# Local-attention stacks: masks copied into the score banks by ScalarE, one VectorE instruction over two banks

## The chip, the cores and the metric

The kernel runs on the eight cores of one Trainium2 chip. Each core computes one of eight batch rows of 256 tokens by itself; there is no exchange between cores. The metric is the device time in microseconds (us) of the slowest core. A core has a matrix engine (TensorE, PE in the profile; PEld is its weight load), VectorE (DVE), ScalarE (ACT), GpSimd (POOL) and SyncE (SP), which issues the DMAs here. Matrix products land in PSUM, eight banks of 512 float32 columns on 128 partitions; everything else lies in SBUF.

## The reference

The input x has shape (8, 256, 128). Three blocks are added to it: half of a stack of six layers, a memory layer, and half of the same stack again. Only the two stacks matter here; in each, per layer:

```
x = attn_layer(shift_tokens(x)) + x      # 16 heads of 64, windows of 32 tokens
x = ffn_layer(shift_tokens(x)) + x       # layer norm, 128 -> 2 x 341, a * gelu(gate), -> 128

q, k normalized per head, scaled and rotated
sim = einsum('bhwie,bhwje->bhwij', q, k2) * 8     # own window of keys and the one before: 64 keys
sim = where(mask, -max, sim);  attn = softmax(sim);  out = attn @ v2
```

The mask hides keys after the query and keys more than 32 tokens back, and in the first window the keys before the sequence. The memory layer between the stacks is a scan over the 256 tokens.

## The kernel before

The activations are kept turned, features on partitions and tokens along columns. A layer is worked on in two halves of 128 tokens, so a stack of six layers is 12 *streams* s (24 in both stacks), and s % 2 is the half. Heads come in pairs (two of 64 features on 128 partitions, e = 0 and 1) and in two *groups* u of four pairs.

Every engine runs through the same list of *slots*. In a slot three streams are in work: stream a is attended, f = a-1 ends its feed-forward layer, and p = a+1 is projected, rotated and turned. In the first slot of a stack there is only p, then a and p, in the last ones a and f, then f. Within a slot the order on each engine is written out by hand, and the engines are tied together by counting semaphores.

TensorE (lines 1000 and below) takes scores of group 0, the hidden product of f (`hidden`, L965 gate half and L968 value half), scores of group 1, the feed-forward output of f (L975), the turned probabilities of group 0 (`probs_T`, L909), projections 0 and 1 (L864), the turned probabilities of group 1, `attend` of group 0 (L926), projections 2 to 4, `attend` of group 1, the turned outputs (`out_T`, L935), projection 5, the turned queries and keys (L879), the output product (L945) and the two means of the layer norm (L956).

`scores` (L888 and L896) writes group u into columns 0 to 255 of two PSUM banks, bank_s[0] for the first head of each pair and bank_s[1] for the second. It first puts the mask there, as the product of an identity with the mask in bfloat16, 256 columns for each bank, and then adds 32 small products. Since both groups use the same columns, group 1 waits until VectorE has read group 0. The float32 products appear as two passes each, so 32 of them are 64 instructions in the rows.

VectorE takes, in a slot: `normalize` of f (L1277, L1282), maxima and subtraction of group 0 (`score_maxima` L1236, `shift_scores` L1245; each two instructions, one for each bank), `gate` of f (L1289, three chunks), maxima and subtraction of group 1, `ffn_out` of f (L1301, L1303), sums and reciprocals of both groups (`prob_sums` L1250, L1252), the rotations of p (`rotate`, L1213 and L1217), the square sums (L1225), and between them the normalization of the attention outputs (`out_norm` L1261, again two instructions, one for each bank of bank_o), and at the end the residual (L1270, L1271).

ScalarE takes the gelus of f (L1125), a table load, exponential of group 0 (`exps` L1096), copy of its turned probabilities (`probs_out` L1101), exponential of group 1, two squares of projections (`fill` L1067), copy of the probabilities of group 1, then value copy (`fill` L1060), squares, norms, and copies out of PSUM (L1090, L1106). GpSimd scales the shifted scores by the query norms (`scale_scores` L1372), adds the rotation products (`turn` L1378) and scales the keys (L1384). SyncE issues the copies of the values into windows and the weight loads of later layers.

The banks of the scores and of the outputs are also used by the scan between the stacks. The semaphore `f_full` counts six products per stream, among them the two halves of the hidden product.

Of the kernel before, what the change touches and what calls it, by code (L numbers as in the profile page):

```python
# [8 lines left out]
ACT = mybir.ActivationFunctionType  # L9
# [13 lines left out]
HALF = 128  # L23
# [78 lines left out]
def build(nc, xT, w_qkv, w_o, w_1, w_2, smalls, scales, mem_w, consts, out, stacks=STACKS):  # L102
    ctx = ExitStack()
    with ctx:
# [132 lines left out]
        bank_t = ps("bank_t", 512)  # L237
        bank_m = ps("bank_m", 512)

        bank_s = [ps("bank_s0", 512), ps("bank_s1", 512)]  # L240
        bank_o = [ps("bank_o0", 512), ps("bank_o1", 512)]

        turn_bank = [bank_t, bank_m]

# [7 lines left out]
        fq_done, fl_done, fr_done, gelu_done, pro_act = sem("fq_done"), sem("fl_done"), sem("fr_done"), sem("gelu_done"), sem("pro_act")  # L252

        xs_done, prod_done, ssq_done, clamp_done = sem("xs_done"), sem("prod_done"), sem("ssq_done"), sem("clamp_done")
        max_done, diff_done, sum_done, rsum_done, o_done = sem("max_done"), sem("diff_done"), sem("sum_done"), sem("rsum_done"), sem("o_done")
        fs_done, fm_done, fn_done, hid_done = (
            sem("fs_done"), sem("fm_done"), sem("fn_done"), sem("hid_done"))
# [571 lines left out]
        def _(pe):  # L829
# [52 lines left out]
            def scores(s, u):  # L882

                _, p, j = place(s)
                pe.wait_ge(qk_done, count(4, s, 2 * u + 1))
                wait(pe, diff_done, count(2, s, u - 1))
                for e in range(2):
                    pe.matmul(bank_s[e][:, 0:256], identb[:, :], mask[:, j, :], start=True, stop=False, skip_group_check=True)  # L888
                for c in range(GROUP_PAIRS):
                    for g in range(HALF_WINDOWS):  # L890
                        t = HALF * j + WINDOW * g
                        lo = 0 if t == 0 else WINDOW
                        for e in range(2):
                            rows = slice(64 * e, 64 * e + 64)
                            at = 64 * c + WINDOW - lo
                            last = pe.matmul(bank_s[e][32 * g:32 * g + 32, at:at + WINDOW + lo],  # L896
                                             q[rows, s % 2, GROUP_PAIRS * u + c, WINDOW * g:WINDOW * g + WINDOW],
                                             k[rows, p, GROUP_PAIRS * u + c, t - lo:t + WINDOW],
                                             start=False, stop=True, skip_group_check=True)
                last.then_inc(s_full, 1)  # L900
# [57 lines left out]
            def hidden(s):  # L958
                layer, p, j = place(s)
                if j == 0:  # L960
                    pe.wait_ge(ffn_in[p], 64 * (layer // 2 + 1))
                pe.wait_ge(fn_done, count(1, s, 0))

                for c, (c0, n) in enumerate(CHUNKS):
                    last = pe.matmul(bank_o[1][0:n, HALF * c:HALF * c + HALF], w1[:, p, FFN + c0:FFN + c0 + n], fn[:, :], start=True, stop=True)  # L965
                last.then_inc(f_full, 1)
                for c, (c0, n) in enumerate(CHUNKS):
                    last = pe.matmul(bank_o[0][0:n, HALF * c:HALF * c + HALF], w1[:, p, c0:c0 + n], fn[:, :], start=True, stop=True)  # L968
                last.then_inc(f_full, 1)

            def ffn_out(s):
                _, p, _ = place(s)
# [68 lines left out]
        def _(act):  # L1041
# [50 lines left out]
            def exps(s, u):  # L1092
# [2 lines left out]
                wait(act, sum_done, count(2, s - 1, u))  # L1095
                act.activation(prob[:, u, :], diff[:, u, :], ACT.Exp).then_inc(prob_done, 1)  # L1096

            def probs_out(s, u):
                act.wait_ge(pt_full, count(2, s, u))
                wait(act, o_full, count(2, s - 1, u))  # L1100
                act.activation(probT[:, u, :], turn_bank[u][:, :], ACT.Copy).then_inc(pt_done, 1)  # L1101

            def out_out(s, u):
                act.wait_ge(ot_full, count(2, s, u))
                wait(act, f_full, count(6, s - 2, 0))
                act.activation(oT[:, s % 2, GROUP_PAIRS * u:GROUP_PAIRS * u + GROUP_PAIRS, :],  # L1106
                               turn_bank[u][:, :].rearrange("p (c t) -> p c t", c=GROUP_PAIRS), ACT.Copy).then_inc(ot_done, 1)

            def ffn_square(s):
                act.wait_ge(f_full, count(6, s, 1))  # L1110
                act.activation(fq[:, :], bank_m[:, HALF:2 * HALF], ACT.Square).then_inc(fq_done, 1)

            def ffn_deviation(s):
                act.wait_ge(f_full, count(6, s, 2))
                act.activation(fl[:, :], bank_m[:, 256:384], ACT.Ln, bias=eps).then_inc(fl_done, 1)
                act.wait_ge(fl_done, count(1, s, 0))
                wait(act, fm_done, count(1, s - 1, 0))
                act.activation(fr[:, :], fl[:, :], ACT.Exp, scale=-0.5).then_inc(fr_done, 1)

            def gelus(s):  # L1120
                _, p, _ = place(s)
                for c, (_, n) in enumerate(CHUNKS):
                    act.wait_ge(f_full, count(6, s, 3))
                    wait(act, hid_done, count(3, s - 1, c))
                    act.activation(gl[0:n, c, :], bank_o[1][0:n, HALF * c:HALF * c + HALF], ACT.Gelu, bias=small[0:n, p, 6 + c:7 + c]).then_inc(gelu_done, 1)  # L1125

            for stack in range(stacks):
# [5 lines left out]
                for slot in slots(stack):  # L1133
# [10 lines left out]
                        fill(p, 1)  # L1144
                    if a is not None:
                        probs_out(a, 1)
                    if p is not None:
                        fill(p, 2)
                        fill(p, 3)
                        fill(p, 4)  # L1150
                        norms(p, 0)
# [19 lines left out]
        def _(dve):  # L1171
# [55 lines left out]
            def clamp(s, u):  # L1227
                dve.wait_ge(ssq_done, count(4, s, 2 * u + 1))
                dve.tensor_scalar(ssq[:, u, :, :], ssq[:, u, :, :], NORM_FLOOR, LN_SHIFT, ALU.max, ALU.mult).then_inc(clamp_done, 1)

            def score_maxima(s, u):

                dve.wait_ge(s_full, count(2, s, u))
                for e in range(2):
                    s3 = bank_s[e][:, 0:256].rearrange("p (c k) -> p c k", c=GROUP_PAIRS)
                    dve.tensor_reduce(smax[:, u, e, :], s3, AX.X, ALU.max).then_inc(max_done, 1)  # L1236

            def shift_scores(s, u):

                wait(dve, prob_done, count(2, s - 1, u))  # L1240
                d = diff[:, u, :].rearrange("p (c e k) -> p c e k", c=GROUP_PAIRS, e=2)
                for e in range(2):
                    dve.wait_ge(max_done, count(4, s, 2 * u + e))
                    s3 = bank_s[e][:, 0:256].rearrange("p (c k) -> p c k", c=GROUP_PAIRS)
                    last = dve.tensor_tensor(d[:, :, e, :], s3, smax[:, u, e, :].unsqueeze(2).to_broadcast([128, GROUP_PAIRS, 64]), ALU.subtract)  # L1245
                last.then_inc(diff_done, 1)

            def prob_sums(s, u):
                dve.wait_ge(prob_done, count(2, s, u))
# [4 lines left out]
            def out_norm(s, u):  # L1254
                dve.wait_ge(o_full, count(2, s, u))
                dve.wait_ge(rsum_done, count(2, s, u))
                wait(dve, ot_full, count(2, s - 1, u))
                for e in range(2):
                    o3 = bank_o[e][:, 0:256].rearrange("p (c d) -> p c d", c=GROUP_PAIRS)
                    r = rsum[:, u, :].rearrange("p (c e) -> p c e", e=2)[:, :, e]  # L1260
                    last = dve.tensor_tensor(o[:, u, :].rearrange("p (c e d) -> p c e d", c=GROUP_PAIRS, e=2)[:, :, e, :], o3,  # L1261
                                             r.unsqueeze(2).to_broadcast([128, GROUP_PAIRS, HEAD_DIM]), ALU.mult)
                last.then_inc(o_done, 1)

            def residual(s):

                _, _, j = place(s)
                t = HALF * j
                dve.wait_ge(f_full, count(6, s, 0))
                dve.tensor_tensor(fs[0:64, t:t + HALF], xs[0:64, t:t + HALF], bank_m[0:64, 0:HALF], ALU.add).then_inc(fs_done, 1)  # L1270
                dve.tensor_tensor(fs[64:128, t + 1:t + HALF + 1], xs[64:128, t + 1:t + HALF + 1], bank_m[64:128, 0:HALF], ALU.add)\  # L1271
                    .then_inc(fs_done, 1)

            def normalize(s):
# [3 lines left out]
                dve.wait_ge(fm_done, count(1, s, 0))  # L1278
                if j == 0:
                    dve.wait_ge(ffn_in[p], 64 * (layer // 2 + 1))  # L1280
                wait(dve, f_full, count(6, s - 1, 4))
                dve.tensor_scalar(fn[:, :], fm[:, :], small[:, p, 0:1], small[:, p, 1:2], ALU.mult, ALU.add).then_inc(fn_done, 1)  # L1282

            def gate(s):
                _, p, _ = place(s)
                for c, (_, n) in enumerate(CHUNKS):
                    dve.wait_ge(gelu_done, count(3, s, c))
                    dve.wait_ge(f_full, count(6, s, 4))
                    dve.scalar_tensor_tensor(out=hid[0:n, c, :], in0=bank_o[0][0:n, HALF * c:HALF * c + HALF], scalar=small[0:n, p, 3 + c:4 + c],  # L1289
                                             in1=gl[0:n, c, :], op0=ALU.add, op1=ALU.mult).then_inc(hid_done, 1)  # L1290

            def ffn_out(s):
                _, p, j = place(s)
                t = HALF * j
                dve.wait_ge(f_full, count(6, s, 5))
                if s % STREAMS < STREAMS - HALVES:
                    out_top, out_low = xs[0:64, t:t + HALF], xs[64:128, t + 1:t + HALF + 1]
                    dve.wait_ge(proj_full, count(6, s + 1, 5))
# [150 lines left out]
```

## Time and profile before

| | us |
|---|---|
| median of 3 runs | 897.32 |
| lowest and highest run | 895.7 and 911.14 |
| the profiled execution's own time | 896.37 |
| its span, slowest core (core 4) | 894.6 |
| spans of the eight cores | 885.4 to 894.6 |
| busy in the span: TensorE, VectorE | 749.0, 684.6 |
| busy in the span: ScalarE, GpSimd | 493.2, 341.5 |

The span runs from the first to the last instruction of a core. The first stack takes up about the first 285 us, the memory layer the stretch to about 610 us, the second stack the rest. Busy time of an engine is the time in which at least one of its instructions ran. Starts in a timeline are us from the start of the span; a row that ends in "x2" merges two instructions that follow each other, and its time is that from the start of the first to the end of the last. An entry in brackets is idle time of the engine before the instruction and what ended it; short ones are not given.

### The profile page before, as it was taken

What the parts mean: (1) busy time and instruction counts of PE and PEld (TensorE: products, weight loads), DVE (VectorE), ACT (ScalarE), POOL (GpSimd) and SP (SyncE); (2) the same over time, 40 slices, a digit from 0 to 9 for tenths busy, and PEclk for the clock granted to TensorE, in tenths of its full rate; (3) what the DMA queues carried; (4) which work ended last, traced back from release to release, by engine and by line L of the source; (5) the groups of instructions that cost most, each with busy time, mean ns of one, the idle gap of its engine ahead of it and who ended that gap; (6) DMA issues with size and microseconds to landing.
All of it is one profiled execution on the core that took longest, in us unless ns stands there. A gap on an engine that the chain in (4) does not pass through costs nothing.

```text
span 894.6 us, 24675 instructions; the slowest of 8 cores (885.4 to 894.6 us)
## 1 busy us (share of the span) xinstructions
PE 749.0 (84%) x9226; PEld 521.7 (58%) x9226; DVE 684.6 (77%) x2343; ACT 493.2 (55%) x1209; POOL 341.5 (38%) x592
## 2 busy tenths in 40 slices
PE   4799999898988668878877888877699998899997
PEld 1466666566667445556655655554366666566666
DVE  3688778788872888788888888785588888777784
ACT  2467777676763224444444444443466766667774
POOL 1454544444442633232223222220444445444440
PEclk9799999999999755555555555555899999999999
DMA  8424262526360000000000000000325362525230
GB/s 246 113 47 132 52 179 52 169 56 161 79 184 2 1 0 1 1 1 0 1 0 1 1 1 1 1 1 0 100 68 139 83 179 53 173 47 176 55 100 8
DMA packets 41855, 59.59 MB, mean 67 GB/s; under 512 B 8588, under 2 KB 27016, under 8 KB 40200
## 3 DMA queue, kind: packets, MB, share of 16 engines
q1 hardware_dynamic: 41736, 58.01, 23.7%
q8 instruction: 73, 1.20, 0.6%
q14 instruction: 46, 0.38, 0.2%
HBM read 34.26 MB, written 0.13 MB: 38 GB/s over the span
## 4 chain that ended last, share of the span: by engine, by line
DVE 27%; issue 17%; PE 10%; POOL 10%; ACT 5%; POOLq 0%; DVEq 0%
DVE poly L495 5%; PE bank_o L605 4%; DVE cap L499 4%; DVE res L528 3%; ACT root L626 3%; POOL turned L1378 3%; POOL diff L1372 3%; DVE bank_o L488 2%; PE bank_s L571 2%; PE bank_p L571 2%; DVE prod L1217 1%; DVE prod L1213 1%; DVE ssq L1225 1%; DVE fac L499 1%; DVE ke L418 1%
## 5 line engine op out<-in xcount | busy, mean ns | idle before, releaser
L605 PE MATMUL bank_o<-terms,ones 128*128 128x40 f32 x512 | 162.6, 424 | 58.8 <-POOL terms L712 43.6
L605 PEld LDWEIGHTS bank_o<-terms,ones 128*128 128x128 f32 x512 | 127.2, 312 | 113.5 <-POOL terms L712 82.2
L864 PE MATMUL bank_p<-wqkv,xs 128*128 128x512 f32 x288 | 152.0, 639 | 19.2 <-DVE prod L1217 8.8
L1378 POOL TENSOR_TENSOR turned<-prod 128x512 f32<-128x512 f32 x96 | 120.2, 1272 | 90.5 <-DVE prod L1217 90.5
L712 POOL TENSOR_TENSOR terms<-fac 128x20 f32<-128x20 f32 x254 | 56.4, 222 | 192.7 <-DVE fac L499 191.6
L633 ACT ACTIVATE w_rows<-cap,res 128x20 f32<-128x20 f32 x256 | 80.0, 313 | 83.3 <-DVE cap L499 74.0
L626 ACT ACTIVATE root<-res 128x1 f32<-128x1 f32 x256 | 51.9, 203 | 88.1 <-DVE res L528 88.1
L1372 POOL TENSOR_TENSOR diff<-diff,rnorm 128x512 f32<-128x512 f32 x48 | 50.0, 1042 | 117.2 <-DVE diff L1245 117.2
L864 PEld LDWEIGHTS bank_p<-wqkv,xs 128*128 128x128 f32 x288 | 48.2, 194 | 76.6 <-DVE prod L1217 37.2
L1384 POOL TENSOR_TENSOR turned<-turned,rnorm 128x512 f32<-128x512 f32 x48 | 50.0, 1043 | 76.3 <-ACT rnorm L1075 76.0
L1067 ACT ACTIVATE sq<-bank_p 128x512 f32<-128x512 f32 x96 | 57.3, 597 | 35.8 <-PE bank_p L864 19.8
L499 DVE SCALAR_TENSOR_TENSOR cap<-res,root 128x1 f32<-128x1 f32 x255 | 56.4, 221 | 23.2 <-ACT root L626 0.3
L1213 DVE TENSOR_TENSOR prod<-bank_p,rots 128x512 f32<-128x512 f32 x96 | 65.9, 687 | 6.3 <-ACT sq L1067 5.4
L879 PE MATMUL bank_p<-const,turned 128*128 128x128 f32 x384 | 59.2, 278 | 12.9 <-DVE prod L1217 7.5
L495 DVE TENSOR_TENSOR_SCAN poly<-w_rows,bank_o 128x40 f32<-128x40 f32 x256 | 60.5, 236 | 8.8
L1217 DVE TENSOR_TENSOR prod<-bank_p,rots 128x512 f32<-128x512 f32 x96 | 65.5, 682 | 0.0
L1225 DVE TENSOR_REDUCE ssq<-sq 128x8 f32<-128x512 f32 x96 | 61.0, 678 | 0.0
L879 PEld LDWEIGHTS bank_p<-const,turned 128*128 128x128 f32 x384 | 44.0, 142 | 20.6 <-DVE prod L1217 14.8
L488 DVE TENSOR_TENSOR bank_o<-res,carry 128x4 f32<-128x4 f32 x256 | 42.4, 166 | 12.4 <-PE bank_o L605 10.7
L528 DVE TENSOR_TENSOR_SCAN res<-w_rows,poly 128x10 f32<-128x10 f32 x256 | 46.0, 180 | 7.6
L1236 DVE TENSOR_REDUCE smax<-bank_s 128x4 f32<-128x256 f32 x96 | 36.3, 420 | 18.3 <-PE bank_s L896 16.5
L926 PEld LDWEIGHTS bank_o<-v,probT 64*32 64x32 f32 x3072 | 34.3, 106 | 26.6 <-issue 26.6
(229 smaller groups left out, 1426.1 us busy)
## 6 DMA issues: line engine op xcount, KB each, us to landing
v<-v_rows SPq DMA_DIRECT2D x360, 64.0 KB
wqkv<-in_w_qkv SPq DMA_DIRECT2D x12, 1536.0 KB, 9.6
wo<-in_w_o SPq DMA_DIRECT2D x12, 512.0 KB, 5.8
w<-in_w SPq DMA_DIRECT2D x12, 341.0 KB
scale_in<-in_scales SPq DMA_DIRECT2D x12, 128.0 KB, 5.2
w<-in_w SPq DMA_DIRECT2D x12, 128.0 KB
const<-in_consts SPq DMA_DIRECT2D x1, 706.0 KB, 6.6
w<-in_w SPq DMA_DIRECT2D x12, 42.5 KB
```

What stands on the lines that cost most here:

```text
L495: dve.tensor_tensor_scan(g.poly[:, t % 2, :], w_row, bank_o[t % 2][:, 0:ROW], 0.0, ALU.mult, ALU.add).then_inc(scan_ready, 1)
L499: return dve.scalar_tensor_tensor(out=out, in0=in0, scalar=scalar, in1=in1, op0=op0, op1=op1)
L528: dve.tensor_tensor_scan(now, w_row[:, 0:RESULTS], g.poly[:, t % 2, SLOTS - 1:ROW:SLOTS], 0.0, ALU.mult, ALU.add).then_inc(scanned, 1)
L605: pe.matmul(bank_o[t % 2][:, 0:ROW], g.ones[:, :], g.terms[:, t, :], start=True, stop=True).then_inc(coef_full, 1)
L626: act.activation(g.root[:, t % 4:t % 4 + 1], now[:, TAU_AT:TAU_AT + 1], ACT.Sqrt).then_inc(root_done, 1)
L633: act.activation(g.w_rows[:, t % (2 * STEPS), :].rearrange("p (a b) -> p a b", b=SLOTS)[:, :, 1:3], g.cap[:, 0:1].unsqueeze(2).to_broadcas ...
L864: pe.matmul(bank_p[i % 2][:, :], xs[:, HALF * j:HALF * j + HALF], wqkv[:, p, at:at + GROUP], start=True, stop=True).then_inc(proj_full, 1)
L879: last = pe.transpose(bank_p[n % 2][:, 128 * c:128 * c + 128], turned[:, n, 128 * c:128 * c + 128], ident)
L1213: dve.tensor_tensor(prod[:, n % 2, 0, :].rearrange("p (h d) -> p h d", d=HEAD_DIM), bank, c_table, ALU.mult).then_inc(prod_done, 1)
L1217: dve.tensor_tensor(prod[:, n % 2, 1, :].rearrange("p (h r d) -> p h r d", h=GROUP_HEADS, r=2), swapped, s_table, ALU.mult)\
L1372: pool.tensor_tensor(d, d, rnorm[:, s % 2, u, 0, :].unsqueeze(2).to_broadcast([128, GROUP_HEADS, 64]), ALU.mult).then_inc(scaled_done, 1)
L1378: pool.tensor_tensor(turned[:, n, :], prod[:, n % 2, 0, :], prod[:, n % 2, 1, :], ALU.add).then_inc(turned_done, 1)
```

## The change

The two score banks become one tensor of 1024 columns, `score_banks`, and the two output banks another, `out_banks`. Four things change.

1. *Masks.* ScalarE gets a new step, `fill_masks(s)`, after the copy of the probabilities of group 1 (`probs_out(a, 1)`): when VectorE has subtracted group 1 of stream s, one ACTIVATE copies the mask of stream s+1 four times, into all 1024 columns. It runs 22 times, for every stream but the last of each stack. TensorE no longer writes masks, except for the first stream of each stack, where two products of 512 columns fill both banks.
2. *Columns.* Group 1 goes to columns 256 to 511 of each bank. Its wait for VectorE's subtraction of group 0 is kept.
3. *One instruction.* Maxima, subtraction and output normalization take both banks in one VectorE instruction of 128x512 in place of two of 128x256. The subtraction now waits for the one maximum instruction of its group.
4. *Semaphores.* The hidden product's halves count in `gate_full` and `value_full`, one for each of three chunks, and `f_full` counts four per stream. The readers wait for the third chunk.

```diff
-        bank_s = [ps("bank_s0", 512), ps("bank_s1", 512)]
-        bank_o = [ps("bank_o0", 512), ps("bank_o1", 512)]
+        score_banks, out_banks = ps("bank_s", 1024), ps("bank_o", 1024)
+        bank_s = [score_banks[:, 0:512], score_banks[:, 512:1024]]
+        bank_o = [out_banks[:, 0:512], out_banks[:, 512:1024]]
...
                 pe.wait_ge(qk_done, count(4, s, 2 * u + 1))
-                wait(pe, diff_done, count(2, s, u - 1))
-                for e in range(2):
-                    pe.matmul(bank_s[e][:, 0:256], identb[:, :], mask[:, j, :], start=True, stop=False, skip_group_check=True)
+                if u:
+                    pe.wait_ge(diff_done, count(2, s, 0))
+                elif s % STREAMS == 0:
+                    wait(pe, diff_done, count(2, s - 1, 1))
+                    for e in range(2):
+                        pe.matmul(bank_s[e][:, 0:512].rearrange("p (u n) -> p u n", u=2), identb[:, :],
+                                  mask[:, j, :].unsqueeze(1).to_broadcast([128, 2, 256]), start=True, stop=False, skip_group_check=True)
+                else:
+                    pe.wait_ge(masks_done, s - s // STREAMS)
...
-                            at = 64 * c + WINDOW - lo
+                            at = 256 * u + 64 * c + WINDOW - lo
...
                 for c, (c0, n) in enumerate(CHUNKS):
-                    last = pe.matmul(bank_o[1][0:n, HALF * c:HALF * c + HALF], w1[:, p, FFN + c0:FFN + c0 + n], fn[:, :], start=True, stop=True)
-                last.then_inc(f_full, 1)
+                    pe.matmul(bank_o[1][0:n, HALF * c:HALF * c + HALF], w1[:, p, FFN + c0:FFN + c0 + n], fn[:, :], start=True, stop=True)\
+                        .then_inc(gate_full, 1)
...
+            def fill_masks(s):
+
+                act.wait_ge(diff_done, count(2, s, 1))
+                act.activation(score_banks[:, :].rearrange("p (b n) -> p b n", b=4), mask[:, (s + 1) % HALVES, :].unsqueeze(1).to_broadcast([128, 4, 256]),
+                               ACT.Copy).then_inc(masks_done, 1)
...
                         probs_out(a, 1)
+                        if (a + 1) % STREAMS:
+                            fill_masks(a)
...
+            def group_of(banks, u, width):
+
+                return banks[:, :].rearrange("p (e n) -> p e n", e=2)[:, :, width * u:width * u + 256].rearrange("p e (c k) -> p e c k", c=GROUP_PAIRS)
+
             def score_maxima(s, u):
 
                 dve.wait_ge(s_full, count(2, s, u))
-                for e in range(2):
-                    s3 = bank_s[e][:, 0:256].rearrange("p (c k) -> p c k", c=GROUP_PAIRS)
-                    dve.tensor_reduce(smax[:, u, e, :], s3, AX.X, ALU.max).then_inc(max_done, 1)
+                dve.tensor_reduce(smax[:, u, :, :], group_of(score_banks, u, 256), AX.X, ALU.max).then_inc(max_done, 1)
...
-                    dve.wait_ge(max_done, count(4, s, 2 * u + e))
-                    s3 = bank_s[e][:, 0:256].rearrange("p (c k) -> p c k", c=GROUP_PAIRS)
-                    last = dve.tensor_tensor(d[:, :, e, :], s3, smax[:, u, e, :].unsqueeze(2).to_broadcast([128, GROUP_PAIRS, 64]), ALU.subtract)
-                last.then_inc(diff_done, 1)
+                dve.wait_ge(max_done, count(2, s, u))
+                dve.tensor_tensor(diff[:, u, :].rearrange("p (c e k) -> p e c k", c=GROUP_PAIRS, e=2), group_of(score_banks, u, 256),
+                                  smax[:, u, :, :].unsqueeze(3).to_broadcast([128, 2, GROUP_PAIRS, 64]), ALU.subtract).then_inc(diff_done, 1)
...
+                dve.tensor_tensor(o[:, u, :].rearrange("p (c e d) -> p e c d", c=GROUP_PAIRS, e=2), group_of(out_banks, u, 0),
+                                  rsum[:, u, :].rearrange("p (c e) -> p e c", e=2).unsqueeze(3).to_broadcast([128, 2, GROUP_PAIRS, HEAD_DIM]), ALU.mult)\
+                    .then_inc(o_done, 1)
```

## Rows read from the trace of the kernel before

**Rows 1.** The page: its span, and the granted TensorE clock in 40 slices, in tenths.

```profile
span 894.6 us, 24675 instructions; the slowest of 8 cores (885.4 to 894.6 us)
...
PEclk9799999999999755555555555555899999999999
```

**Rows 2.** Timeline of one slot, first part: start, time, engine, line, operation, idle before.

```profile
724.88 0.83 PE L968 MATMUL bank_o<-fn,w 128*128 128x128 f32 x6
...
725.66 0.38 PE L888 MATMUL bank_s<-mask,identb 128*128 128x256 bf16 x2
...
725.82 0.86 DVE L1289 SCALAR_TENSOR_TENSOR hid<-bank_o,small,gl 128x128 f32<-128x128 f32 x3 [0.30 <-ACT gl L1125]
725.97 0.68 PEld L896 LDWEIGHTS bank_s<-k,q 64*32 64x32 f32 x64 [0.21 <-issue]
725.97 0.84 PE L896 MATMUL bank_s<-k,q 64*32 64x32 f32 x64
...
726.85 0.76 DVE L1236 TENSOR_REDUCE smax<-bank_s 128x4 f32<-128x256 f32 x2 [0.17 <-PE bank_s L896]
...
727.52 0.74 DVE L1245 TENSOR_TENSOR diff<-bank_s,smax 128x256 f32<-128x256 f32 x2
...
728.34 1.04 POOL L1372 TENSOR_TENSOR diff<-diff,rnorm 128x512 f32<-128x512 f32 x1 [1.71 <-DVE diff L1245]
...
728.70 0.60 ACT L1101 ACTIVATE probT<-bank_t 128x512 f32<-128x512 f32 x1 [0.74 <-PE bank_t L909]
...
729.42 0.63 ACT L1096 ACTIVATE prob<-diff 128x512 f32<-128x512 f32 x1
...
730.08 0.69 DVE L1250 TENSOR_REDUCE psum<-prob 128x8 f32<-128x512 f32 x1 [0.22 <-ACT prob L1096]
```

**Rows 3.** Timeline of the same slot, second part, from the rotations on.

```profile
731.04 0.69 DVE L1213 TENSOR_TENSOR prod<-bank_p,rots 128x512 f32<-128x512 f32 x1
...
731.64 0.68 DVE L1217 TENSOR_TENSOR prod<-bank_p,rots 128x512 f32<-128x512 f32 x1
...
733.54 0.60 ACT L1060 ACTIVATE v_rows<-bank_p 128x512 f32<-128x512 f32 x1 [1.48 <-PE bank_p L864]
...
734.62 0.74 DVE L1261 TENSOR_TENSOR o<-bank_o,rsum 128x256 f32<-128x256 f32 x2
734.74 0.60 ACT L1067 ACTIVATE sq<-bank_p 128x512 f32<-128x512 f32 x1 [0.59 <-DVE ssq L1225]
735.37 0.69 DVE L1213 TENSOR_TENSOR prod<-bank_p,rots 128x512 f32<-128x512 f32 x1
...
736.65 0.75 DVE L1261 TENSOR_TENSOR o<-bank_o,rsum 128x256 f32<-128x256 f32 x2
...
737.31 0.69 DVE L1213 TENSOR_TENSOR prod<-bank_p,rots 128x512 f32<-128x512 f32 x1
...
738.65 0.66 PE L879 MATMUL bank_p<-const,turned 128*128 128x128 f32 x4 [0.38 <-DVE prod L1217]
...
741.13 0.28 DVE L1270 TENSOR_TENSOR fs<-xs,bank_m 64x128 f32<-64x128 f32 x1 [0.19 <-PE bank_m L945]
```

**Rows 4.** Timeline of the slot before: gate of f and maxima of group 1.

```profile
705.25 1.06 DVE L1289 SCALAR_TENSOR_TENSOR hid<-bank_o,small,gl 128x128 f32<-128x128 f32 x3 [0.35 <-ACT gl L1125]
...
706.25 0.76 DVE L1236 TENSOR_REDUCE smax<-bank_s 128x4 f32<-128x256 f32 x2
```

**Rows 5.** VectorE's waits, 650 to 868 us: total, times, longest.

```profile
DVE smax L1236 <- PE bank_s L896: 1.4, 7, 0.3
```

**Rows 6.** Groups by form, 100 to 290 us: shapes, count, busy, mean ns, idle before.

```profile
L1225 DVE TENSOR_REDUCE ssq<-sq 128x8 f32<-128x512 f32 x32 | 20.3, 678 | 0.0
...
L1236 DVE TENSOR_REDUCE smax<-bank_s 128x4 f32<-128x256 f32 x32 | 12.1, 420 | 2.1 <-PE bank_s L896 1.7
...
L1111 ACT ACTIVATE fq<-bank_m 128x128 f32<-128x128 f32 x9 | 2.5, 277 | 4.5 <-PE bank_m L956 3.8
```

**Rows 7.** Timeline of the first attending slot of the second stack.

```profile
642.83 0.58 PE L888 MATMUL bank_s<-mask,identb 128*128 128x256 bf16 x2 [1.72 <-DVE diff L1245]
```

More of the change, by code:

```diff
@@ L254, in build @@
         xs_done, prod_done, ssq_done, clamp_done = sem("xs_done"), sem("prod_done"), sem("ssq_done"), sem("clamp_done")
+        masks_done, gate_full, value_full = sem("masks_done"), sem("gate_full"), sem("value_full")
         max_done, diff_done, sum_done, rsum_done, o_done = sem("max_done"), sem("diff_done"), sem("sum_done"), sem("rsum_done"), sem("o_done")
@@ L964, in hidden @@
                 for c, (c0, n) in enumerate(CHUNKS):
-                    last = pe.matmul(bank_o[1][0:n, HALF * c:HALF * c + HALF], w1[:, p, FFN + c0:FFN + c0 + n], fn[:, :], start=True, stop=True)
-                last.then_inc(f_full, 1)
+                    pe.matmul(bank_o[1][0:n, HALF * c:HALF * c + HALF], w1[:, p, FFN + c0:FFN + c0 + n], fn[:, :], start=True, stop=True)\
+                        .then_inc(gate_full, 1)
                 for c, (c0, n) in enumerate(CHUNKS):
-                    last = pe.matmul(bank_o[0][0:n, HALF * c:HALF * c + HALF], w1[:, p, c0:c0 + n], fn[:, :], start=True, stop=True)
-                last.then_inc(f_full, 1)
+                    pe.matmul(bank_o[0][0:n, HALF * c:HALF * c + HALF], w1[:, p, c0:c0 + n], fn[:, :], start=True, stop=True).then_inc(value_full, 1)
             def ffn_out(s):
@@ L1104, in out_out @@
                 act.wait_ge(ot_full, count(2, s, u))
-                wait(act, f_full, count(6, s - 2, 0))
+                wait(act, f_full, count(4, s - 2, 0))
                 act.activation(oT[:, s % 2, GROUP_PAIRS * u:GROUP_PAIRS * u + GROUP_PAIRS, :],
@@ L1109, in ffn_square @@
             def ffn_square(s):
-                act.wait_ge(f_full, count(6, s, 1))
+                act.wait_ge(f_full, count(4, s, 1))
                 act.activation(fq[:, :], bank_m[:, HALF:2 * HALF], ACT.Square).then_inc(fq_done, 1)
             def ffn_deviation(s):
-                act.wait_ge(f_full, count(6, s, 2))
+                act.wait_ge(f_full, count(4, s, 2))
                 act.activation(fl[:, :], bank_m[:, 256:384], ACT.Ln, bias=eps).then_inc(fl_done, 1)
@@ L1122, in gelus @@
                 for c, (_, n) in enumerate(CHUNKS):
-                    act.wait_ge(f_full, count(6, s, 3))
+                    act.wait_ge(gate_full, count(3, s, 2))
                     wait(act, hid_done, count(3, s - 1, c))
@@ L1229, in clamp @@
                 dve.tensor_scalar(ssq[:, u, :, :], ssq[:, u, :, :], NORM_FLOOR, LN_SHIFT, ALU.max, ALU.mult).then_inc(clamp_done, 1)
+            def group_of(banks, u, width):
+                return banks[:, :].rearrange("p (e n) -> p e n", e=2)[:, :, width * u:width * u + 256].rearrange("p e (c k) -> p e c k", c=GROUP_PAIRS)
             def score_maxima(s, u):
                 dve.wait_ge(s_full, count(2, s, u))
-                for e in range(2):
-                    s3 = bank_s[e][:, 0:256].rearrange("p (c k) -> p c k", c=GROUP_PAIRS)
-                    dve.tensor_reduce(smax[:, u, e, :], s3, AX.X, ALU.max).then_inc(max_done, 1)
+                dve.tensor_reduce(smax[:, u, :, :], group_of(score_banks, u, 256), AX.X, ALU.max).then_inc(max_done, 1)
             def shift_scores(s, u):
                 wait(dve, prob_done, count(2, s - 1, u))
-                d = diff[:, u, :].rearrange("p (c e k) -> p c e k", c=GROUP_PAIRS, e=2)
-                for e in range(2):
-                    dve.wait_ge(max_done, count(4, s, 2 * u + e))
-                    s3 = bank_s[e][:, 0:256].rearrange("p (c k) -> p c k", c=GROUP_PAIRS)
-                    last = dve.tensor_tensor(d[:, :, e, :], s3, smax[:, u, e, :].unsqueeze(2).to_broadcast([128, GROUP_PAIRS, 64]), ALU.subtract)
-                last.then_inc(diff_done, 1)
+                dve.wait_ge(max_done, count(2, s, u))
+                dve.tensor_tensor(diff[:, u, :].rearrange("p (c e k) -> p e c k", c=GROUP_PAIRS, e=2), group_of(score_banks, u, 256),
+                                  smax[:, u, :, :].unsqueeze(3).to_broadcast([128, 2, GROUP_PAIRS, 64]), ALU.subtract).then_inc(diff_done, 1)
             def prob_sums(s, u):
@@ L1257, in out_norm @@
                 wait(dve, ot_full, count(2, s - 1, u))
[L1258 to L1263, printed above, removed]
+                dve.tensor_tensor(o[:, u, :].rearrange("p (c e d) -> p e c d", c=GROUP_PAIRS, e=2), group_of(out_banks, u, 0),
+                                  rsum[:, u, :].rearrange("p (c e) -> p e c", e=2).unsqueeze(3).to_broadcast([128, 2, GROUP_PAIRS, HEAD_DIM]), ALU.mult)\
+                    .then_inc(o_done, 1)
             def residual(s):
@@ L1268, in residual @@
                 t = HALF * j
-                dve.wait_ge(f_full, count(6, s, 0))
+                dve.wait_ge(f_full, count(4, s, 0))
                 dve.tensor_tensor(fs[0:64, t:t + HALF], xs[0:64, t:t + HALF], bank_m[0:64, 0:HALF], ALU.add).then_inc(fs_done, 1)
@@ L1280, in normalize @@
                     dve.wait_ge(ffn_in[p], 64 * (layer // 2 + 1))
-                wait(dve, f_full, count(6, s - 1, 4))
+                wait(dve, value_full, count(3, s - 1, 2))
                 dve.tensor_scalar(fn[:, :], fm[:, :], small[:, p, 0:1], small[:, p, 1:2], ALU.mult, ALU.add).then_inc(fn_done, 1)
@@ L1287, in gate @@
                     dve.wait_ge(gelu_done, count(3, s, c))
-                    dve.wait_ge(f_full, count(6, s, 4))
+                    dve.wait_ge(value_full, count(3, s, 2))
                     dve.scalar_tensor_tensor(out=hid[0:n, c, :], in0=bank_o[0][0:n, HALF * c:HALF * c + HALF], scalar=small[0:n, p, 3 + c:4 + c],
@@ L1294, in ffn_out @@
                 t = HALF * j
-                dve.wait_ge(f_full, count(6, s, 5))
+                dve.wait_ge(f_full, count(4, s, 3))
                 if s % STREAMS < STREAMS - HALVES:
```

## The prediction

> **What bounds the kernel now.** I read the page first: the span of the profiled core is 894.6 us, TensorE's granted clock is at or near full in both stacks and about half between them [rows 1]. The change touches only the stacks, so the scan between them (about 300 to 600 us) is left alone. The questions for the stacks are which chain carries one slot to the next and whether the edited instructions lie on it. The timeline of one slot answers this. A slot attends stream a, ends the feed-forward of a-1 and projects a+1; the steady ones are 20.6 us apart (`hid` at 705.25 and 725.82 [rows 2, 4]) and there are 22 (11 in each stack) that hold both an attention and a feed-forward.
>
> In the timeline the reader is to see a relay. The value products end at 725.71 and `hid` runs 725.82 to 726.68; then VectorE waits 0.17 for the scores of group 1, which end at 726.81 because they stand behind the two mask products in TensorE's queue. Maxima and subtraction of group 1 follow (726.85 and 727.52, done 728.26), GpSimd scales for 1.04 us, the exponential of group 1 starts at 729.42 and the sum at 730.08 [rows 2]. The rotations start only at 731.04, behind that sum and its reciprocal, and from there VectorE has next to no gap until the last square sums [rows 3]. So a later or earlier subtraction of group 1 moves the rotations, the projections behind them and the transposes. The loop closes over the output product, the residual at 741.13, the layer norm and the next hidden product.
>
> Two neighbours limit what can be won. ScalarE's own branch (copy of the turned probabilities, 728.70 to 729.30) ends only 0.12 before the exponential [rows 2]; since an instruction can start a little before its forerunner on the engine ends (VectorE's maxima do, by 0.06 [rows 4]), I cap a gain there at 0.2 per slot. And rotation 2 (735.37) waits for a square that ended at 735.34, not for the first normalization of the outputs at 734.62 [rows 3].
>
> **Mask products of group 1.** Two products of 0.38 us together leave TensorE's queue. The score products begin 0.31 behind the first mask product (725.97 against 725.66) [rows 2]. Without it they can begin when the value products end, near 725.7, and end near 726.5, before `hid` does at 726.68. They still wait for the subtraction of group 0: the other columns take no wait away. VectorE then starts the maxima right behind `hid`, as it does in the slot at 706.25, 0.06 before `hid` ends [rows 4]. In ten slots of stack two it waited seven times for these scores, 1.4 us in all, 0.2 each [rows 5]; with the 0.06 of overlap that is 0.26, cut to the cap of 0.2. Seven tenths of 22 slots are 15, so 3.0 us. In the other seven the gap is too short to be listed as a wait; I take 0.15 for six and nothing for the one like [rows 4], 0.9 us. Term: **3.9 us**. Ends: nothing (the scores stay late for another reason) and 22 times 0.26, 5.7.
>
> **Mask products of group 0.** They end before the scores, and the hidden product and the maxima of group 0 wait for the normalized `fn`, not for the scores; nothing is gained. The cover is the layer norm ahead; if it were gone, 0.3 a slot would be at stake. In the first slot of each stack the two products grow from 256 to 512 columns, and those of group 1 (0.58 us there [rows 7]) vanish. The columns are the same in number, the one before and the other after the first subtraction, so I take zero, with 0.5 us either way for each stack.
>
> **The copy of the masks.** No ScalarE write into PSUM is in the trace. A 128x512 ACTIVATE takes 0.60 us [rows 3], a 128x128 one 0.28 [rows 6], so 0.83 ns a column: 128x1024 is 1.03 us. That is the lower end. The upper: four pieces of 256 columns, each paying the start again, 4 x (0.28 + 0.11) = 1.56 us. I take 1.03, since it is one instruction of a plain pattern. It stands behind the copy of the second probabilities, where ScalarE is idle 1.48 us until the value copy at 733.54 [rows 3]. The value copy ends at 734.14 and the next square starts at 734.74; the projection that waits for its bank runs in between, so of these 0.60 I count half as free: both ends are hidden, up to 1.78 us. Queued behind it are the value copy and two squares. Its own wait, the subtraction of group 1, ended 4 us earlier; TensorE's new wait for it comes some 10 us later. No DMA is added, and nothing on SP's or GpSimd's queue is passed. Cost: zero, 22 times.
>
> **One VectorE instruction for two.** A 128x256 maximum takes 0.42, a pair 0.67 start to next start, since the second starts before the first ends; 128x512 forms take 0.69 with starts 0.60 apart [rows 2, 3, 6]. Instructions over two banks with these patterns are not in the trace; the rotations are nearest (PSUM source, 512 columns, three free dimensions), so I take 0.69. *Maxima and subtraction of group 1*: before, 726.85 to 728.26, 1.41. After, the subtraction waits for the whole maximum: 0.69 + 0.03 (the distance of such a wait: square sum ends 735.34, rotation starts 735.37) + 0.69 = 1.41. No gain. *Group 0's* pair lies in front of `hid`, which waits for the products anyway; the merge is hidden there, 0.3 us of cover. *Output normalization, group 0*: hidden by the square [rows 3]. *Group 1*: 736.65 to 737.31 is 0.66, becomes 0.60, and rotation 3, the transposes at 738.65, the output product and the residual at 741.13 are behind it [rows 3]. 0.07 x 22 = **1.5 us**. Ends: nothing, and 0.13 a slot if the pair really costs the 0.74 that its row shows, 2.9 us. In the last slot of a stack both normalizations are exposed, 4 x 0.07 = **0.3 us**.
>
> Here a rule speaks for another size. The row: two maxima of 0.42 occupy 0.67, so the start of one is mostly under the end of the other. The Trainium skill, "VectorE: DVE Perf Modes", section "The DRAIN you can't avoid", says that the next operation does not start until the pipeline has emptied, and advises fewer operations. By that rule the pair would occupy 0.84 and each merge save 0.15; the trace does not agree.
>
> **Semaphores.** The counts of the hidden products are split in two semaphores; gelu and gate still wait for all three chunks. Zero.
>
> **Sum.** 3.9 + 1.5 + 0.3 = 5.7 us. The profiled execution took 896.37 us, 1.8 more than its span; 896.37 - 5.7 = 890.7. The median of the runs is 897.32, 0.9 above it, the lowest 895.7; I forecast **891**.
>
> **The rivals.**
> 1. *The scores are not sooner*: what holds group 1's scores is the 0.21 us of issue gap ahead of their first weight load [rows 2], and it stays behind the value products. Then only the merges count: 896.4 - 1.8 = 894.6. For it: the gap is there behind both kinds of product. Against: the load still begins sooner by the mask's time. Chance 0.2.
> 2. *The merged instructions are dear* (slower). Crossing a bank in the pattern restarts the instruction, so each takes 2 x 0.42 = 0.84. Place: between `hid` and the rotations. Maxima, wait, subtraction: 1.71 against 1.41, 0.30 lost; normalization of group 1: 0.76 to the next start against 0.66, 0.10 lost; less the 0.2 of the mask products: 0.2 x 22 = 4.4 slower, 901. It decides from a duration D with 2D + 0.03 - 1.41 + D - 0.08 - 0.66 = 0.2, so D = 0.77. Against: the rotations' three dimensions cost nothing extra. Chance 0.12.
> 3. *Each merge saves a whole start*, 0.42 + 0.42 - 0.69 = 0.15, with three on the path, and 0.2 from the masks: 0.65 x 22 = 14.3, 882. Speaks against it: the 0.67 of the pairs. Chance 0.07. (The skill's rule above would give this.)
> 4. *The copy does not fit*: it takes over 1.78 us. Each 0.1 beyond costs up to 2.2 us; at 2.1 us that is 7.0 lost, against 5.7 won: 898. Chance 0.03.
> 5. *TensorE's clock falls.* It loses 0.76 us of work in 20.6. At the low clock the mask pair took 0.58 rather than 0.38 [rows 2, 7]; half the work of a slot at that rate would put it tens of us up, over 920. In the stacks' slices the granted clock stays at nine tenths or more with gaps of TensorE bigger than this one [rows 1]. Chance 0.03.
>
> **Numbers.** The forecast case has 0.55. Its own range runs from 886.8 (5.7 + 2.9 + 1.0 for the starts) to 894. Rival 1 lies at 894.6 and repeats scatter by about 1 us, rival 2 partly below 900, so the range is 885 to 899; what is outside is rival 3, most of 5 and a part of 2. Two per cent, which is 18 us and about what a measurement tells from no change, is reached by no case but the clock's or a far dearer copy: faster 0.03, same 0.93, slower 0.04.
>
> **What would show it.** Right: maxima of group 1 starting 0.05 before `hid` ends, in every slot; merged instructions of 0.68 to 0.70; the mask copy about 1.0 us, followed by idle time of ScalarE before the value copy; slots 20.3 to 20.4 apart. Wrong: maxima still waiting for scores (rival 1), merged rows near 0.84 (rival 2), the exponential of group 1 held by the probability copy with no change of the slot (the cap was too kind), a value copy that waits for nothing (rival 4), or a granted clock under 1 in the slots. The point I trust least is that 0.2 at the exponential travels through the whole loop: a second chain just behind it, such as GpSimd's turns, would swallow it, and the result would be near rival 1's.

## The result and the profile after

The changed kernel takes 891.1 us in the median of four runs (889.93 to 892.83), against a median of 896.68 for the kernel before. One execution of the kernel before, at 911.14, ran in a slower state of the chip, which lifts this median (896.05 without it) and is left out of the ratio on record: 0.9952, with an interval from 0.9937 to 0.9967. So the change is faster by half a per cent, clear of the scatter, far inside 2%. The ratio makes it about 4.3 us, with an interval from 3.0 to 5.6; the distance of the medians as they stand, 5.6, is at the far end. The forecast was 891, a gain of 5.7. The profiled execution of the changed kernel took 892.83 us, the slowest of its four; its span is 891.0 on core 3. Of the kernel before, the profiled execution took 896.37 with 894.6 on core 4. So the two profiled executions differ by 3.5 us.

The page of the changed kernel, its span and the granted TensorE clock in 40 slices:

```profile
span 891.0 us, 24369 instructions; the slowest of 8 cores (886.0 to 891.0 us)
...
PEclk9999999998999755555555555555899999999999
```

The slices of the stacks stand at nine tenths or more except for two. The tenth, at eight, holds the stalled slot that is taken up below; the 29th, at eight too, holds the start of the second stack and is at eight in [rows 1] as well. So nothing shows the clock falling for the missing mask products.

Next the same slot as [rows 2], from the timeline of the changed kernel. Line numbers moved: L976 is the value half of the hidden product, L904 the score products, L1300 `hid`, L1253 the maxima, L1259 the subtraction, L1383 GpSimd's scaling, L1114 the copy of the turned probabilities, L1103 the exponential, L1264 the sum. Starts are us from the start of each span, so only distances compare.

```profile
724.84 0.83 PE L976 MATMUL bank_o<-fn,w 128*128 128x128 f32 x6
...
725.60 0.68 PEld L904 LDWEIGHTS bank_s<-k,q 64*32 64x32 f32 x64 [0.15 <-issue]
725.60 0.84 PE L904 MATMUL bank_s<-k,q 64*32 64x32 f32 x64
725.78 0.86 DVE L1300 SCALAR_TENSOR_TENSOR hid<-bank_o,small,gl 128x128 f32<-128x128 f32 x3 [0.36 <-ACT gl L1138]
...
726.56 0.68 DVE L1253 TENSOR_REDUCE smax<-bank_s 128x8 f32<-128x512 f32 x1
...
727.34 0.69 DVE L1259 TENSOR_TENSOR diff<-bank_s,smax 128x512 f32<-128x512 f32 x1
...
728.11 1.04 POOL L1383 TENSOR_TENSOR diff<-diff,rnorm 128x512 f32<-128x512 f32 x1 [1.57 <-DVE diff L1259]
...
728.67 0.60 ACT L1114 ACTIVATE probT<-bank_t 128x512 f32<-128x512 f32 x1 [0.74 <-PE bank_t L917]
...
729.19 0.63 ACT L1103 ACTIVATE prob<-diff 128x512 f32<-128x512 f32 x1
...
729.85 0.69 DVE L1264 TENSOR_REDUCE psum<-prob 128x8 f32<-128x512 f32 x1 [0.22 <-ACT prob L1103]
```

The reader is to see three things. The score products start at 725.60, 0.07 before the value products end at 725.67; there is no mask pair between. The scores end at 726.44, before `hid` does at 726.64, and the maxima start at 726.56, 0.08 ahead of the end of `hid`. And behind the maximum, which ends at 727.24, VectorE stands still for 0.10 before the subtraction at 727.34.

The second part of that slot answers to [rows 3]. L1108 is the new copy of the masks, L1067 the value copy, L1272 the output normalization, L1228 a rotation, L881 the transposes, L1244 the clamp of the square sums, L1281 the residual; the last row is the `hid` of the next slot.

```profile
730.80 0.69 DVE L1228 TENSOR_TENSOR prod<-bank_p,rots 128x512 f32<-128x512 f32 x1
...
731.72 1.04 ACT L1108 ACTIVATE bank_s<-mask 128x1024 f32<-128x1024 bf16 x1
...
733.31 0.60 ACT L1067 ACTIVATE v_rows<-bank_p 128x512 f32<-128x512 f32 x1 [0.55 <-PE bank_p L866]
...
735.13 0.69 DVE L1228 TENSOR_TENSOR prod<-bank_p,rots 128x512 f32<-128x512 f32 x1
...
736.41 0.68 DVE L1272 TENSOR_TENSOR o<-bank_o,rsum 128x512 f32<-128x512 f32 x1
...
737.01 0.68 DVE L1228 TENSOR_TENSOR prod<-bank_p,rots 128x512 f32<-128x512 f32 x1
...
738.35 0.66 PE L881 MATMUL bank_p<-const,turned 128*128 128x128 f32 x4 [0.31 <-DVE prod L1232]
...
739.51 1.19 DVE L1244 TENSOR_SCALAR ssq<-ssq 128x16 f32<-128x16 f32 x1
...
740.83 0.28 DVE L1281 TENSOR_TENSOR fs<-xs,bank_m 64x128 f32<-64x128 f32 x1
...
746.18 0.86 DVE L1300 SCALAR_TENSOR_TENSOR hid<-bank_o,small,gl 128x128 f32<-128x128 f32 x3 [0.43 <-ACT gl L1138]
```

The mask copy runs 731.72 to 732.76, and ScalarE then still idles 0.55 before the value copy at 733.31, which waits for the same projection as before. The second normalization (736.41) is followed by rotation 3 0.60 later, where [rows 3] have 0.66. The groups by form of the changed kernel give the merged instructions over a stretch of the second stack (columns as in [rows 6]), and one line for the mask copy gives shortest, median and longest in ns:

```profile
L1272 DVE TENSOR_TENSOR o<-bank_o,rsum 128x512 f32<-128x512 f32 x22 | 15.0, 681 | 0.5 <-PE bank_o L934 0.5
L1259 DVE TENSOR_TENSOR diff<-bank_s,smax 128x512 f32<-128x512 f32 x20 | 13.8, 692 | 2.1
...
L1253 DVE TENSOR_REDUCE smax<-bank_s 128x8 f32<-128x512 f32 x20 | 13.6, 680 | 0.3 <-PE bank_s L904 0.3
```

```profile
L1108 ACT ACTIVATE bank_s<-mask x22: 1037/1037/1038, 38.4 to 854.6; 128x1024 f32<-128x1024 bf16 x22
```

### The profile page after: what moved, and what is told of

Read it like the earlier page. It is cut to its first block, busy times and chain, and to the rows that moved or that the text cites. A ratio compares the mean times of both kernels' runs of the same rounds, so it can differ in the third digit from the quotient of the medians.

```text
span 891.0 us, 24369 instructions; the slowest of 8 cores (886.0 to 891.0 us)
## 1 busy us (share of the span) xinstructions
PE 738.9 (83%) x9134; PEld 515.3 (58%) x9134; DVE 677.5 (76%) x2199; ACT 512.8 (58%) x1231; POOL 341.5 (38%) x592
## 4 chain that ended last, share of the span: by engine, by line
DVE 26%; issue 18%; POOL 10%; PE 10%; ACT 5%; POOLq 0%; DVEq 0%
DVE poly L497 5%; PE bank_o L607 4%; DVE cap L501 4%; POOL turned L1389 3%; DVE res L530 3%; ACT root L628 3%; POOL diff L1383 3%; DVE bank_o L490 3%; PE bank_s L573 2%; PE bank_p L573 2%; DVE ssq L1240 1%; DVE prod L1228 1%; DVE prod L1232 1%; DVE fac L501 1%; POOL turned L1395 1%
## 5 line engine op out<-in xcount | busy, mean ns | idle before, releaser
L1383 POOL TENSOR_TENSOR diff<-diff,rnorm 128x512 f32<-128x512 f32 x48 | 50.0, 1042 | 111.7 <-DVE diff L1259 111.7
L1228 DVE TENSOR_TENSOR prod<-bank_p,rots 128x512 f32<-128x512 f32 x96 | 65.8, 686 | 9.1 <-ACT sq L1074 6.7
L881 PE MATMUL bank_p<-const,turned 128*128 128x128 f32 x384 | 59.7, 280 | 11.4 <-DVE prod L1232 6.0
L881 PEld LDWEIGHTS bank_p<-const,turned 128*128 128x128 f32 x384 | 44.4, 143 | 18.9 <-DVE prod L1232 13.1
L1288 DVE TENSOR_TENSOR fm<-bank_m,fr 128x128 f32<-128x128 f32 x24 | 7.0, 292 | 53.8 <-ACT fr L1131 53.8
```

Of the source, the lines that this page charges most:

```text
L881: last = pe.transpose(bank_p[n % 2][:, 128 * c:128 * c + 128], turned[:, n, 128 * c:128 * c + 128], ident)
L1228: dve.tensor_tensor(prod[:, n % 2, 0, :].rearrange("p (h d) -> p h d", d=HEAD_DIM), bank, c_table, ALU.mult).then_inc(prod_done, 1)
L1383: pool.tensor_tensor(d, d, rnorm[:, s % 2, u, 0, :].unsqueeze(2).to_broadcast([128, GROUP_HEADS, 64]), ALU.mult).then_inc(scaled_done, 1)
```

## What was not tried

No further kernel was run, so nothing below rests on an experiment. It rests on the timed runs and on two traces, in which the same slot comes back 22 times. Four edits would separate what the traces leave joined, and they are what a reader with the chip should run first: masks back on TensorE with the merged VectorE instructions kept; masks on ScalarE with all VectorE pairs kept; only maxima and subtraction as pairs again; only the output normalization as pairs. By the table below, the first should keep about 0.3 us of the gain, from the last slots, and the fourth should lose 22 x 0.06 = 1.3 us of it and these 0.3. The third is the one I could not call: it wins 1.3 us if the subtraction alone sets the exponential, and nothing if the copy of the probabilities stands in its way. All of these are estimates. That the copy by ScalarE is free is seen only from where it lies, not from a kernel with a longer copy.

## Where the time came from

A slot without a stall is measured from one `hid` to the next. Before, it is 20.57 from 705.25 to 725.82 [rows 2, 4], and 20.65 from there to the first of these rows of the timeline before:

```profile
746.47 0.86 DVE L1289 SCALAR_TENSOR_TENSOR hid<-bank_o,small,gl 128x128 f32<-128x128 f32 x3 [0.34 <-ACT gl L1125]
...
767.33 0.86 DVE L1289 SCALAR_TENSOR_TENSOR hid<-bank_o,small,gl 128x128 f32<-128x128 f32 x3 [0.30 <-ACT gl L1125]
```

After, the slot above lasts 20.40, from 725.78 to 746.18, against the 20.65 of the same stream. That is 0.25, and it can be laid out along the chain, each distance from the two timelines of that slot:

| from start to start | before | after | |
|---|---|---|---|
| `hid` to maxima of group 1 | 1.03 | 0.78 | -0.25 |
| maxima to subtraction | 0.67 | 0.78 | +0.11 |
| subtraction to GpSimd's scaling | 0.82 | 0.77 | -0.05 |
| scaling to exponential | 1.08 | 1.08 | 0 |
| exponential to first rotation | 1.62 | 1.61 | -0.01 |
| second normalization to rotation 3 | 0.66 | 0.60 | -0.06 |
| everything else in the slot | | | 0.01 |

The masks gain 0.25 at the head. The merged maxima and subtraction give back 0.06: from the start of the maxima to the end of the subtraction it was 1.41 before and is 0.78 + 0.69 = 1.47 now. The merged normalization gains 0.06. Net 0.25.

This is the profiled core of each kernel, and it is not like all others. In the trace of the kernel before, cores 0, 2, 4 and 6 start these maxima 1.02 or 1.03 behind `hid` (medians over the slots without a stall), but cores 1, 3, 5 and 7 start them at 0.93 or 0.94. Core 1 in this slot (starts from its own span):

```profile
723.08 0.86 DVE L1289 SCALAR_TENSOR_TENSOR hid<-bank_o,small,gl 128x128 f32<-128x128 f32 x3 [0.40 <-ACT gl L1125]
...
724.01 0.76 DVE L1236 TENSOR_REDUCE smax<-bank_s 128x4 f32<-128x256 f32 x2
```

After the change all eight cores have 0.78 or 0.79. The slots answer to it: before, two neighbouring clean slots last 20.57 and 20.65 on the first four cores and 20.50 and 20.56 on the others; after, they last 20.33 and 20.40 on all. So the gain of a slot is 0.24 or 0.25 on four cores and 0.16 or 0.17 on the other four, and the cores that had the longer wait gain more by just that. Over the 22 slots this is 5.3 us on the one kind and 3.6 on the other. In the last slot of a stack two exposed normalizations follow each other; one is now

```profile
874.67 0.69 DVE L1272 TENSOR_TENSOR o<-bank_o,rsum 128x512 f32<-128x512 f32 x1 [0.58 <-PE bank_o L934]
```

0.69 rather than the 0.76 of a pair there, so four of them make 0.3. Together the clean slots should give 5.6 us on the one kind of core, 3.9 on the other, 4.8 in the mean. The ratio makes it about 4.3. The 5.6 of the profiled core equals the distance of the medians only because the 911.14 lifts the one of them.

**The stalled slots.** In both traces some slots are longer because TensorE stops in the middle of the small products with the values, with nothing that the profile names as the cause ("issue"). TensorE's waits, total, times and longest, before and after:

```profile
PE bank_o L926 <- issue: 4.6, 3, 1.7
```

```profile
PE bank_o L934 <- issue: 4.5, 4, 3.3
```

The totals are alike. The after trace has the longest one, in the slot between these two rows of VectorE's timeline, 26.30 us apart:

```profile
194.93 0.86 DVE L1300 SCALAR_TENSOR_TENSOR hid<-bank_o,small,gl 128x128 f32<-128x128 f32 x3 [0.36 <-ACT gl L1138]
...
221.23 0.86 DVE L1300 SCALAR_TENSOR_TENSOR hid<-bank_o,small,gl 128x128 f32<-128x128 f32 x3 [0.43 <-ACT gl L1138]
```

That slot is 5.9 us longer than the clean 20.40 of its kind. TensorE's timeline in it shows the 64 passes broken off after 33, and the next group of four passes, the transposed outputs, in 1.11 us, where it takes 0.66 elsewhere:

```profile
204.58 0.48 PE L934 MATMUL bank_o<-v,probT 64*32 64x64 f32 x33
208.35 0.68 PE L934 MATMUL bank_o<-v,probT 64*32 64x64 f32 x31 [3.29 <-issue]
208.96 1.11 PE L943 MATMUL bank_t<-const,o 128*128 128x128 f32 x4
```

The windows of that stretch (length, busy time of PE, PEld, DVE, ACT and POOL with instructions, granted clock, DMA share, GB/s) show what lies around it:

```profile
200.00:205.00 5.00, 4.72 (x108) 2.27 (x107) 4.91 (x9) 3.52 (x6) 2.50 (x2) 1.00 0.93 252
205.00:210.00 5.00, 1.71 (x43) 1.48 (x36) 1.71 (x5) 0.81 (x3) 2.27 (x2) 0.75 0.78 199
210.00:215.00 5.00, 5.00 (x21) 3.61 (x20) 2.37 (x5) 2.64 (x6) 1.27 (x1) 0.57 0.05 14
215.00:221.00 6.00, 5.30 (x100) 4.49 (x98) 2.50 (x6) 4.36 (x10) 2.39 (x3) 1.00 0.32 78
```

The DMA engines are near full, with 252 GB/s, when the issue stops; after the 3.29 us of idle time the clock is granted at 0.57, a mix of its two levels, 1.2 and 2.4 GHz, and only in the next stretch fully again. So a stall of 3.3 cost 5.9. On the profiled core of the kernel before, the slot from 767.33 took 22.37, which is 1.7 too much, and the last slot of the first stack 19.89 where that of the second has 17.16.

The place of a stop is no chance. In the trace of the kernel before, all eight cores stop in the sixth slot of the first stack with the same 8 of 64 passes left, for 0.63 to 2.55 us. Cores 0 and 5:

```profile
168.44 0.32 PE L926 MATMUL bank_o<-v,probT 64*32 64x64 f32 x8 [2.00 <-issue]
```

```profile
167.51 0.41 PE L926 MATMUL bank_o<-v,probT 64*32 64x64 f32 x8 [2.00 <-issue]
```

The changed kernel has no stop there. It stops with 31 passes left in the eighth slot, on cores 0 to 3 alone (0.86, 1.89, 3.00 and 3.29 us), and in the second slot of the second stack with 3 passes left, on seven of the eight cores (0.55 to 1.60). The first on core 0, the second on core 4:

```profile
208.25 0.46 PE L934 MATMUL bank_o<-v,probT 64*32 64x64 f32 x31 [0.86 <-issue]
```

```profile
690.27 0.30 PE L934 MATMUL bank_o<-v,probT 64*32 64x64 f32 x3 [1.60 <-issue]
```

So the stops go with a place in the order of instructions, and the change moved them; how long one lasts differs from core to core. Each kernel has one trace, so what the stops cost it in general isn't known. In these two, the 22 slots together became 3.5 us shorter in the mean of the cores where the clean slots alone give 4.8: the stalled and otherwise longer ones took 1.3 more after the change. That the DMA load causes a stop is argued from its place, not shown.

**The stack starts.** Between 27 and 32 us the clock was granted at 0.57 on the profiled core before and at 1.00 on that after:

```profile
27.00:32.00 5.00, 2.61 (x70) 1.93 (x70) 1.26 (x4) 1.06 (x2) 0.95 (x1) 0.57 0.58 131
```

```profile
27.00:32.00 5.00, 2.15 (x107) 1.61 (x108) 1.38 (x2) 1.21 (x3) 1.43 (x2) 1.00 0.70 153
```

With it the first `hid` comes 1.1 us sooner. This is a difference of cores and not of kernels: core 3 has 1.00 in the kernel before too, and core 4 has 0.58 in the changed one. In the second stack it is the other way round: from 632 to 640 us the clock was granted at 1.00 before and 0.85 after. The eight cores together say more. From the first rotation of a stack to its first `hid` it takes, in the mean of the cores, 36.4 us before and 36.9 after in the first stack (35.6 to 37.1 and 36.0 to 37.3), and 35.7 and 36.4 in the second (35.1 to 36.6 and 35.4 to 37.0). So the starts did not gain; they lost 0.5 and 0.8 us. The ranges overlap, and the reason is open: on core 6 one piece of it is a stop of 1.32 us among the value products of the first attending slot.

Added up over the mean of the cores, the profiled spans fell by 1.65 us, from 889.75 to 888.10: 3.5 won in the slots, 1.0 lost up to the first `hid` (0.5 of it ahead of the first rotation) and 0.95 lost between the last `hid` of the first stack and the first of the second. The other three executions of the changed kernel have means of 885.6 to 887.0, so this one was the slowest, and two single executions can't fix the parts outside the clean slots.

## Why the prediction was right, and where it was not

- **Mask products of group 1.** Forecast 0.2 a slot from a cap; on the profiled core the maxima start 0.25 sooner and 0.19 arrives at the exponential (3.60 from `hid` before, 3.41 after); on cores 1, 3, 5 and 7 they start only 0.15 sooner. The mechanism is the predicted one: the scores end before `hid` and VectorE goes on without a gap. In the trace after, 19 of the 22 slots show the start 0.07 or 0.08 before the end of `hid`. The forecast said every slot; in the other three the maxima start 0.08, 0.26 and 0.42 behind it.
- **The slot taken for nothing.** [rows 4] was misread. There `hid` lasts 1.06 rather than 0.86, and the scores end only at 706.22; the maxima at 706.25 followed the scores, and the gap looked negative because `hid` ran long as well. That slot lay 1.00 from `hid` to maxima like the others and gained like them. So on this core the count was 22, not 15 at 0.2 and six at 0.15, and the term that arrives is 22 x 0.19 = 4.2 us, not 3.9. On the four cores with the shorter wait about 0.09 a slot arrives, which the sum, made from one core, could not see.
- **The wait behind the maximum.** This step failed. I took 0.03 us, the distance from a ScalarE square to a rotation; measured is 0.10, 22 times. It makes the merge of maxima and subtraction a loss of 0.06 a slot where the sum had nothing. The total did not suffer, because the start of the maxima gained 0.25 and the sum had let only 0.2 of it through: 0.25 - 0.06 = 0.19. The sum had put the limit on the copy of the probabilities, and the wait used up the same room.
- **The cap.** The exponential starts at 729.19, 0.08 before the copy of the probabilities ends at 729.27, and 0.04 behind GpSimd. The two now overlap as much as neighbours do elsewhere, so GpSimd and the copy end as good as together. The rows do not tell which of the two it waited for last. Whether pairs for maxima and subtraction would bring the exponential the last 0.06 forward, or the copy would hold it, stays open.
- **Merged durations.** 680 to 692 ns against the 0.69 assumed; two banks in one pattern cost nothing extra. Rival 2 needed 0.77 or more and is excluded.
- **Output normalization.** 0.06 against 0.07 a slot; the first one is hidden behind the square, as said. At the end of its path there is little left: the residual starts 0.13 behind the end of the clamp at 740.70, which lasts 1.19 us for 16 columns, against 0.16 for the other clamp, for a reason that the rows do not give. By these rows, a further gain above 0.1 on this path would meet the clamp; no run tried it.
- **The mask copy.** 1.04 us against 1.03, hidden with 0.55 left. Rival 4 is excluded for this size. The Trainium skill, "ScalarE: Activation LUTs", section "What ACT_TABLE_LOAD costs", gives an ACTIVATE with immediate scale and bias 186 ns plus 0.833 ns a column. An estimate from that page for 1024 columns is 1039 ns; the trace agrees with 1037.
- **Rival 1** (the scores are not sooner) falls with the start at 725.60; the issue gap of 0.15 remains but lies under the end of the value products. **Rival 3** (each merge saves a whole start) falls with the table. The section "The DRAIN you can't avoid" of the Trainium skill, "VectorE: DVE Perf Modes", which the prediction named there, also says that a next operation which isn't held starts earlier; the pairs here, with starts 0.34 apart at 0.42 each, so 0.08 before the end, agree with that. **Rival 5** falls with the clock of the page; its argument that the stacks' slices all stood at nine tenths was a misreading, as the second slice of [rows 1] is at seven.
- **The loop.** That a gain at the exponential travels round was the least trusted point. The rest of this slot did not move by more than 0.01, so nothing swallowed it.
- **The stack starts.** The sum took them as nothing, with 0.5 us either way each. In the mean of the cores they took 0.5 and 0.8 us more.
- **The number.** 891 against 891.1 is closer than the working earns. The sum left out the 0.06 lost by the merge, the four cores that gain less and the longer stack starts; it gained by letting only 0.2 of the 0.26 through and by counting one slot for nothing. It gave a gain of 5.7 where the ratio gives about 4.3, with 5.6 as the far end of its interval. The way the gain arises was right; that the two times meet within 0.1 us is luck.

## What to carry to other kernels

Look for setup products that stand in a queue between two things of which the second is on the path: their own time is small, but the engine that waits behind them gets most of it back, here 0.25 of 0.38 us on four cores and 0.15 on four, until the next chain stands in its way. Before two dependent pairs are merged, count the overlap that the pairs have and the wait that the merged form needs; merging maxima and subtraction lost 0.06 us of the chain's length here, while merging a step with independent neighbours won 0.06. And add up the chain start to start on both traces, on every core, before comparing totals: one slot of one core, times 22, gave 5.6 us and seemed to close the account, while the mean of the eight cores has 4.8 in the clean slots, and stalled slots and stack starts took most of that back in the profiled executions.

## What the runs showed of the hardware

A VectorE instruction that waits for the one before it starts 0.10 us behind its end here (maximum to subtraction, 727.24 to 727.34), while one that doesn't starts about 0.08 before it (maxima behind `hid`, 726.56 against 726.64). The two differ by 0.18 us, but they are not the same pair of operations. Nearer is the pair form before the change: there the subtraction waits only for the first of two maxima and starts 0.09 before the end of the second (727.52 against 727.61, [rows 2]). From that to 0.10 behind the end is 0.19 us, the price of the dependence here. The Trainium skill, "VectorE: DVE Perf Modes", section "The DRAIN you can't avoid", reports that eight copies took as long with a semaphore after each as with one after the last, 13.88 us, and says that the semaphore costs nothing extra there; for a maximum and the subtraction that waits for it, these rows do not agree. Between the sum and its reciprocal the distance was only 0.03 (sum ended 730.54, reciprocal at 730.57), so the price depends on the pair, and what sets it stays open.

ScalarE wrote 1024 columns over two PSUM banks in one instruction in 1037 or 1038 ns, 22 times out of 22. From the 0.60 us of a copy of 512 columns out of PSUM, that is 0.85 ns for each further column, so the second bank cost nothing that these rows show.
